# The mLSTM stage of a gated eight-layer block, rewritten with its gates on partitions and its work in units of two batches

## The chip, the cores and the metric

The kernel runs on 1 core of one Trainium2 chip. The metric is the device time of one execution in microseconds (us), the median of several runs. The core has five engines with queues of their own: TensorE (PE in the profile; PEld is its weight load), VectorE (DVE), ScalarE (ACT), GpSimd (POOL) and SyncE (SP, which issues the transfers). They wait for each other by semaphores.

## The reference, cut to what matters

The block has four gated pairs of an attention-like layer and a feed-forward layer; x holds 16 batches of 128 tokens of 128 features. The change lies in the third attention-like layer, an mLSTM cell with 4 heads of 32 features. Its q is the normalised x, its k and v are both the context:

```
ig = einsum('bsf,hf->bsh', concat(q, k, v), igate_w) + igate_b
fg = einsum('bsf,hf->bsh', concat(q, k, v), fgate_w) + fgate_b
cs = cumsum(log_sigmoid(fg)); cs_shift = [0, cs[:-1]]
log_D = where(causal, cs[s] - cs_shift[t], -inf) + ig[t]
max_log_D = max over t;  D = exp(log_D - max_log_D)
C = (qh . kh / sqrt(32)) * D
normaliser = maximum(abs(sum_t C), exp(-max_log_D))
h = (C / (normaliser + 1e-8)) @ vh
out = layernorm(h, per head) * (1 + out_w)
x = x + tanh(g_xattn[2]) * out
```

## The kernel before

All of x, the context and its transpose (ctxT) stay in SBUF. Layers run one after the other, each over four groups of four batches (GB = 4, NG = 4); each engine has its own program per layer (l2a_pe, l2a_dve, l2a_act, l2a_pool for this one), and the order on every engine is written out by hand. The stage before (l1f) ends with the update of group 3 on VectorE (line 316); it also prepares the normalised x of this stage's group 0. POOL works off the weights of the last layer there (lines 2002 to 2009) and then only computes one power per group (norm_pool, line 290).

For each group TensorE turns the normalised x (turn_pe, line 304), forms the gates as 128 tokens by 8 columns per batch (lines 1299, 1300), and, once VectorE and ScalarE have made log sigmoid of them, forms cumulative sums by two triangular matmuls (1305, 1306), turns the result into 16 rows (1308) and turns the running maximum back (1310). VectorE scans the running maximum (1206) and splits its negative into three bf16 terms (1208 to 1212), since they go through bf16 one-hot matmuls.

Then come the four heads (heads, products). For each head and four batches: a bf16 matmul that puts -1e30 on the future (1316), four one-hot matmuls that spread the maxima (1319), and four score matmuls of 32 rows (1323), all four of a head in the same 32 rows. ScalarE takes the exponent (1140, one instruction per batch, with a bias per key), VectorE multiplies scores and exponents for 512 columns (scaled, 1226), and TensorE multiplies by the values with a column of ones (1338, 33 columns). Scores and exponents have two banks each, so a head runs ahead of the next.

VectorE then divides by the normaliser (1246 to 1256), centres the result (1262 to 1264), squares it and sums (1265, 1266); ScalarE makes the deviation (1146, 1147); VectorE scales (1270, 1272) and updates x (316). In a turn of the loop this tail lies beside the first heads of the next group. The next stage (l2f) begins with a transpose of group 0 (1569), which waits for the update of the last group (begun).

Other lines named below belong to later stages: 1922 is the value product of the last attention layer (128 rows by 32 columns, four column groups), 1903 its scores (32 rows, four row groups, one bank each), 1893 its mask (bf16, 512 columns), 2020 POOL's product of 512 columns, 1405 ScalarE's copy of 512 columns out of PSUM. A float32 matmul stands in the profile as two instructions.

## Time and profile before

| | us |
|---|---|
| median of 3 runs | 910.28 (910.15 to 911.6) |
| the profiled execution | 912.23 |
| its span | 909.7 |
| TensorE busy | 635.5 (70%) |
| VectorE busy | 539.1 (59%) |
| ScalarE busy | 304.9 (34%) |
| POOL busy | 156.2 (17%) |

The span is the time between the first and the last instruction of the profiled execution. Busy shares are means over all eight layers; what one layer's change is worth has to be read in that layer's stretch. The chain of waits follows the work that ended last backwards from releaser to releaser. The granted clock is given as a share of 2.4 GHz: 0.50 is 1.2 GHz. Times in rows are counted from the span's start.

### The profile page before, as it was taken

To read this page: it belongs to the slowest core of one execution; us is meant where nothing else is said; L and a number is where in the kernel's file an instruction comes from. 1 tells how busy PE (TensorE), PEld (TensorE's weight loads), DVE (VectorE), ACT (ScalarE), POOL (GpSimd) and SP (SyncE) were. 2 spreads that over 40 slices of the span, in tenths; PEclk is the share of its full clock that TensorE was granted. 3 is DMA by queue.
4 is the path that set the end of the run, shared out by engine and by line. 5 is a ranking of instruction groups with operands and counts; after the bars stand their busy time and mean duration, and the time that the engine had idled before them with its cause. 6 is when DMAs were issued, how large, how long until landed. Compare 5 with 4: busy or idle time off the path is not lost.

```text
span 909.7 us, 11488 instructions
## 1 busy us (share of the span) xinstructions
PE 635.5 (70%) x3999; PEld 409.4 (45%) x3999; DVE 539.1 (59%) x1245; ACT 304.9 (34%) x687; POOL 156.2 (17%) x156
## 2 busy tenths in 40 slices
PE   2563820374442777775888986899988889888797
PEld 1442410341111433332777873466665555555454
DVE  2666588569996755652344465789874545444243
ACT  3221468500001343333332221454553344442311
POOL 1101600044440220223200000233331000000000
PEclk9876865677775987976555557899999999998889
DMA  9200000000000000000000000000000000000001
GB/s 372 108 0 0 1 1 0 0 0 1 0 0 0 0 0 0 0 1 0 1 0 0 0 1 0 1 1 2 1 2 1 1 1 2 1 1 1 1 0 47
DMA packets 2202, 12.52 MB, mean 14 GB/s; under 512 B 240, under 2 KB 624, under 8 KB 1008
## 3 DMA queue, kind: packets, MB, share of 16 engines
q1 hardware_dynamic: 2160, 11.96, 3.2%
q8 instruction: 27, 0.44, 0.2%
q14 instruction: 15, 0.12, 0.0%
HBM read 10.91 MB, written 1.05 MB: 13 GB/s over the span
## 4 chain that ended last, share of the span: by engine, by line
PE 36%; issue 34%; DVE 19%; POOL 6%; ACT 3%; DMA 1%; DVEq 0%; POOLq 0%; SPq 0%; ACTq 0%
PE bank L1323 4%; POOL area L780 3%; PE bank L1338 3%; PE bank L1563 3%; PE bank L1622 2%; PE bank L1593 2%; PE bank L713 2%; PE bank L701 2%; DVE xn L260 2%; PE bank L304 1%; DVE area L1826 1%; POOL area L915 1%; PE bank L1611 1%; PE bank L1893 1%; DMA area<-in_seq 1%
## 5 line engine op out<-in xcount | busy, mean ns | idle before, releaser
L290 POOL TENSOR_TENSOR rstd<-var,minus_half 128x4 f32<-128x4 f32 x28 | 30.2, 1077 | 451.3 <-DVE var L243 451.3
L1826 DVE TENSOR_REDUCE area<-bank 128x8 f32<-128x1024 f32 x32 | 38.9, 1221 | 70.1 <-PE bank L1903 70.1
L829 PE MATMUL bank<-area,pack 128*128 128x512 f32 x64 | 37.5, 751 | 36.2 <-POOL area L780 36.2
L304 PE MATMUL bank<-pack,xn 128*128 128x128 f32 x80 | 18.4, 372 | 57.6 <-DVE xn L260 22.8
L713 PE MATMUL bank<-area 128*128 128x128 f32 x96 | 14.9, 330 | 55.1 <-DVE area L679 55.1
L260 DVE TENSOR_SCALAR xn<-x_all,mean,rstd 128x128 f32<-128x128 f32 (+1 forms) x112 | 46.8, 480 | 4.7 <-POOL rstd L290 4.6
L310 ACT ACTIVATE area<-bank 128x512 f32<-128x512 f32 (+1 forms) x12 | 7.2, 596 | 123.5 <-PE bank L304 123.5
L1422 ACT ACTIVATE area<-bank,area 128x128 f32<-128x128 f32 x128 | 45.0, 377 | 8.1 <-DVE area L1458 8.1
L2020 POOL TENSOR_TENSOR area<-area 128x512 f32<-128x512 f32 x32 | 33.3, 1039 | 74.1 <-DVE area L1481 74.1
L304 PEld LDWEIGHTS bank<-pack,xn 128*128 128x128 f32 x80 | 12.3, 187 | 68.1 <-issue 36.1
L1807 ACT ACTIVATE area<-bank 128x1024 f32<-128x1024 f32 x32 | 31.0, 1021 | 31.2 <-PE bank L1913 31.2
L829 PEld LDWEIGHTS bank<-area,pack 128*128 128x128 f32 x64 | 15.3, 247 | 57.7 <-DVE area L798 33.9
L713 PEld LDWEIGHTS bank<-area 128*128 128x128 f32 x96 | 14.5, 244 | 56.1 <-DVE area L679 56.1
L915 POOL TENSOR_TENSOR area<-area 128x512 f32<-128x512 f32 x16 | 20.7, 1292 | 104.4 <-DVE area L974 97.7
L1025 PE MATMUL bank<-pack,area 128*128 128x512 f32 x64 | 38.4, 685 | 0.0
L1893 PE MATMUL bank<-c_mask,identb 128*128 128x512 bf16 x128 | 34.8, 396 | 1.9 <-ACT area L1791 1.9
L974 DVE TENSOR_TENSOR area<-area 128x512 f32<-128x512 f32 x32 | 21.3, 690 | 23.5 <-POOL area L915 12.8
L868 ACT ACTIVATE area<-bank 128x512 f32<-128x512 f32 x32 | 19.1, 597 | 45.5 <-PE bank L1025 26.7
L780 POOL TENSOR_TENSOR area<-ctx,k_rot 128x512 f32 (+1 forms) x32 | 33.8, 1092 | 0.0
L1323 PE MATMUL bank<-xnT,area 32*128 32x128 f32 x128 | 33.1, 436 | 0.0
L1140 ACT ACTIVATE area<-bank,area 128x128 f32<-128x128 f32 x64 | 18.2, 368 | 36.6 <-PE bank L1319 36.6
L1323 PEld LDWEIGHTS bank<-xnT,area 32*128 32x128 f32 x128 | 28.4, 323 | 3.1 <-issue 3.1
(342 smaller groups left out, 1591.1 us busy)
## 6 DMA issues: line engine op xcount, KB each, us to landing
pack<-in_pack SPq DMA_DIRECT2D x1, 1607.0 KB, 19.9
pack<-in_pack SPq DMA_DIRECT2D x1, 1276.5 KB, 16.4
pack<-in_pack SPq DMA_DIRECT2D x1, 1092.0 KB, 18.2
x_all<-in_x SPq DMA_DIRECT2D x1, 1024.0 KB, 5.0
area<-in_cell SPq DMA_DIRECT2D x1, 1024.0 KB, 7.4
area<-in_seq SPq DMA_DIRECT2D x1, 1024.0 KB, 9.4
ctxT<-in_ctxT SPq DMA_DIRECT2D x1, 1024.0 KB, 11.1
ctx<-in_ctx SPq DMA_DIRECT2D x1, 1024.0 KB, 13.2
```

What stands on the lines that cost most here:

```text
L260: last = dve.tensor_scalar(xn[:, b, :], group(x_all, i, b, 1), mean[:, b:b + 1], rstd[:, b:b + 1], ALU.subtract, ALU.mult)
L304: last = pe.transpose(by4(0)[:, b, :], src[:, b, :], W("ident"))
L713: last = pe.matmul(by4(1 + k)[:, b, :], q[:, c, b * 128:b * 128 + 128], f_wT[:, 6 + c, :], start=(c == 0), stop=(c == C0 - 1))
L780: pool.tensor_tensor(r_kv[:, n, :].rearrange("p (h e d) -> p h e d", h=8, e=DH8), l1a_half(v, n, True), l1a_half(k, n, False), ALU.mult).t ...
L829: pe.matmul(bank[n][:, :], W("causalT"), r_kv[:, n, :], start=True, stop=True)\
L1025: pe.matmul(bank[4 + m % 2][:, :], e_x1[:, b, :], W("l1_expertT", half * 512, 512), start=False, stop=True)\
L1323: mm = pe.matmul(by4(6 + h % 2)[:, b, :], m_kT[rows, b, :], xnT[rows, b, :], start=True, stop=True)
L1422: last = act.activation(t_p[b % 2][:, half, c, :], by4(2 * (b % 2) + half)[:, c, :], ACT.Exp, bias=t_nmax[b % 2][:, half, c:c + 1], accum_ ...
L1807: act.activation(c_e[b % 2][:, 2 * half:2 * half + 2, :], two(4 + 2 * half), ACT.Exp).then_inc(l3a_e, 1)
L1826: dve.tensor_reduce(most[:, 2 * half:2 * half + 2, :], two(2 * half).rearrange("p r (s k) -> p r s k", s=4), AX_X, ALU.max, negate=True).t ...
L1893: pe.matmul(by4(k + r), identb[:, :], c_mask[:, which, :].unsqueeze(1).to_broadcast([128, 4, S]), start=True, stop=False)
L2020: pool.tensor_tensor(p, p, bc(t_r[b % 2][:, half, :], C2, -S), ALU.mult).then_inc(l2f_p, 1)
```

## The change

The stage is written anew; the other layers keep their code. The gates now have their token axis on the columns and one row per batch and head: for head h, rows 32h to 32h+3 (keys) and 32h+4 to 32h+7 (queries) of a 128-row tile. They come from 64 matmuls per group (gates), whose weights are 32-column windows of a mostly zero tile (m_gw). The cumulative sum and the running maximum are two scans on VectorE (maxima). The exponent's argument is a matmul of 32 rows per head and batch over m_A (key terms, and ones for the queries) and m_V (one image per batch, made by ScalarE), on top of the future's -1e30, which 16 tiles of 32 by 32 put down. The work goes in eight units of two batches (u = 0 to 7); heads have banks 0 to 3, with exponents in the first half of a bank and scores in the second. Exponents are two ScalarE instructions of 512 columns per unit, their products with the scores two on VectorE. The values are centred beforehand (centred, on POOL), so that the result needs no centring; the variance is taken from ScalarE's squares, and one factor per row holds normaliser and deviation. POOL normalises x (normed_x) and adds the result to x (update). Loops are written out in place of hardware loops, and the stage's buffers lie at another place of the work area (from 12288 on). The one-hot tile, its clearing on POOL and its filling on ScalarE (l1a_act) go; l2f_pool no longer makes its first power, since normed_x does so earlier. The packed weights lose 28 columns net.

The diff, cut to its core; what it removes is printed above.

```diff
-        areas[0] = 0
+        areas[0] = 12288
+        NU, UB = B // 2, 2
+        m_gw = work(2 * 2 * H4, 35)
...
+            def forget(g):
+                act.wait_ge(l2a_gates_psum, g + 1)
+                ended(act.activation(m_l, bank[7][:, S:2 * S], ACT.Abs, bias=W("l2_gateb", 1, 1)))
+                ended(act.activation(m_l, m_l, ACT.Exp, scale=-1.0))
+                act.activation(m_l, m_l, ACT.Ln, bias=1.0).then_inc(l2a_log, 1)
+
+            def rows(g):
+                act.wait_ge(l2a_M, g + 1)
                 for b in range(GB):
+                    last = act.activation(m_V[g % 2][:, b, :], m_M, ACT.Identity, bias=W("l2_sel", 6 + b, 1),
+                                          scale=W("l2_sel", 2 + b, 1))
+                last.then_inc(l2a_V, 1)
+
...
+            def decay(u, half):
+                act.wait_ge(l2a_psum, u + 1)
+                heads = slice(2 * half, 2 * half + 2)
+                act.activation(m_d[:, heads, :], l2a_by_head(0)[:, heads, :], ACT.Exp).then_inc(l2a_d, 1)
+
+            def squares(u):
+                l2a_hv_done(act, u)
+                if u >= 1:
+                    act.wait_ge(l2a_var, 2 * u - 1)
+                act.activation(m_sq, l2a_hv(u)[:, :, 0:DH32], ACT.Square).then_inc(l2a_sq, 1)
+
...
+            turned_x(0)
+            forget(0)
+            rows(0)
             end(0)
+            for u in range(NU + 1):
+                g, odd = divmod(u, 2)
+                if u < NU:
+                    decay(u, 0)
+                    decay(u, 1)
+                if u >= 1:
+                    squares(u - 1)
+                if not odd and g + 1 < NG:
+                    turned_x(g + 1)
+                if odd and g + 1 < NG:
+                    rows(g + 1)
+                if u >= 1:
+                    deviation(u - 1)
+                if not odd and g + 1 < NG:
+                    forget(g + 1)
+                if odd and g + 1 < NG:
+                    end(g + 1)
             ended.straight_over()
 
         def l2a_dve(dve, ended):
...
+            def means(g):
+                ended(dve.tensor_reduce(m_mean[g % 2], group(ctx, g).rearrange("p (n d) -> p n d", d=DH32), AX_X, ALU.add))
+                dve.tensor_scalar(m_mean[g % 2], m_mean[g % 2], 1.0 / DH32, None, ALU.mult).then_inc(l2a_mean, 1)
+
+            def maxima(g):
+                dve.wait_ge(l2a_log, g + 1)
+                ended(dve.tensor_scalar(m_mn, bank[7][:, S:2 * S], W("l2_gateb", 1, 1), 0.0, ALU.add, ALU.min))
+                ended(dve.tensor_tensor_scan(m_cs[:, 1:], m_mn, m_l, 0.0, ALU.add, ALU.subtract))
+                ended(dve.scalar_tensor_tensor(m_a, bank[7][:, 0:S], W("l2_gateb", 0, 1), m_cs[:, 0:S], ALU.add, ALU.subtract))
+                dve.tensor_tensor_scan(m_M, m_zero, m_a, -BIG, ALU.add, ALU.max).then_inc(l2a_M, 1)
+                dve.tensor_scalar(m_A[g % 2], m_a, W("l2_sel", 0, 1), W("l2_sel", 1, 1), ALU.mult, ALU.add).then_inc(l2a_A, 1)
+                dve.wait_ge(l2a_M, g + 1)
+                dve.tensor_tensor(m_mm, m_cs[:, 1:], m_M, ALU.add).then_inc(l2a_mm, 1)
+
+            def weighted(u, half):
+                dve.wait_ge(l2a_d, 2 * u + half + 1)
+                if u >= 2:
+                    l2a_hv_done(dve, u - 2)
+                heads = slice(2 * half, 2 * half + 2)
+                dve.scalar_tensor_tensor(m_c[u % 2][:, heads, :], l2a_by_head(1)[:, heads, :], DH32 ** -0.5,
+                                         m_d[:, heads, :], ALU.mult, ALU.mult).then_inc(l2a_c, 1)
+
+            def variance(u):
+                g, half = divmod(u, 2)
+                dve.wait_ge(l2a_sq, u + 1)
                 dve.tensor_reduce(m_var, m_sq, AX_X, ALU.add).then_inc(l2a_var, 1)
+                if half == 0:
+                    dve.wait_ge(l2a_end, g + 1)
+                    ended(dve.tensor_scalar(m_end[g % 2], m_end[g % 2], MLSTM_EPS, None, ALU.add))
+                end = m_end[g % 2].rearrange("p h b -> p b h")[:, UB * half:UB * half + UB, :]
+                hv = l2a_hv(u)[:, :, DH32].rearrange("p (b h) -> p b h", b=UB)
+                den = m_den.rearrange("p (b h) -> p b h", b=UB)
+                ended(dve.tensor_scalar(den, hv, -1.0, MLSTM_EPS, ALU.mult, ALU.add))
+                ended(dve.scalar_tensor_tensor(den, hv, MLSTM_EPS, den, ALU.add, ALU.max))
+                ended(dve.tensor_tensor(den, den, end, ALU.max))
+                ended(dve.reciprocal(m_r, m_den))
+                dve.wait_ge(l2a_var, 2 * u + 1)
+                ended(dve.tensor_tensor(m_var, m_var, m_r, ALU.mult))
+                dve.tensor_tensor(m_var, m_var, m_r, ALU.mult).then_inc(l2a_var, 1)
+
+            def normed(u):
+                dve.wait_ge(l2a_rs, u + 1)
+                ended(dve.tensor_tensor(m_r, m_r, m_rs, ALU.mult))
+                if u >= 2:
+                    l2a_updated(dve, u - 2)
+                dve.tensor_tensor(m_t[u % 2], l2a_hv(u)[:, :, 0:DH32], bc(m_r, UB * H4, -DH32), ALU.mult).then_inc(l2a_t, 1)
+
+            means(0)
+            norm_stats_dve(dve, ended, L2A, 1)
+            maxima(0)
+            for u in range(NU + 1):
+                g, odd = divmod(u, 2)
+                if u < NU:
+                    weighted(u, 0)
+                    weighted(u, 1)
+                if odd and g + 1 < NG:
+                    maxima(g + 1)
+                if not odd and g + 1 < NG:
+                    means(g + 1)
+                if u >= 1:
+                    variance(u - 1)
+                    normed(u - 1)
+                if odd:
+                    then = (L2A, g + 2) if g + 2 < NG else (L2F, 0)
+                    if then[0] < layers and g + 2 <= NG:
+                        if then[0] == L2F:
+                            dve.wait_ge(x_updated, X0 + 4 * L2A + 1)
+                        norm_stats_dve(dve, ended, *then)
+            dve.wait_ge(x_updated, X0 + 4 * L2A + NG)
             ended.straight_over()
+
...
+        def l2a_pool(pool, ended):
+            def centred(g):
+                v = group(ctx, g).rearrange("p (n d) -> p n d", d=DH32)
+                pool.wait_ge(l2a_mean, g + 1)
+                pool.tensor_tensor(m_v[:, g * GB * H4:(g + 1) * GB * H4, 0:DH32], v, bc(m_mean[g % 2], GB * H4, -DH32), ALU.subtract)\
+                    .then_inc(l2a_v, 1)
+
+            def normed_x(l, i):
+                norm_pool(pool, l, i)
+                pool.wait_ge(ln_rstd, normed(l) + i + 1)
+                if i > 0:
+                    pool.wait_ge(xnT_psum, turned(l) + i)
+                for b in range(GB):
+                    last = pool.tensor_scalar(xn[:, b, :], group(x_all, i, b, 1), mean[:, b:b + 1], rstd[:, b:b + 1],
+                                              ALU.subtract, ALU.mult)
+                last.then_inc(xn_ready, 1)
+
+            def update(u):
+                pool.wait_ge(l2a_t, u + 1)
+                t = m_t[u % 2].rearrange("p n d -> p (n d)").rearrange("p (b d) -> p b d", b=UB)
+                ended(pool.tensor_tensor(t, t, m_scale.unsqueeze(1).to_broadcast([128, UB, D]), ALU.mult))
+                x = x_all[:, u * UB * D:(u + 1) * UB * D].rearrange("p (b d) -> p b d", b=UB)
+                pool.tensor_tensor(x, x, t, ALU.add).then_inc(l2a_unit if u % 2 == 0 else x_updated, 1)
+
+            centred(0)
+            pool.wait_ge(l2a_const, 1)
+            normed_x(L2A, 1)
+            for u in range(NU + 1):
+                g, odd = divmod(u, 2)
+                if u >= 2:
+                    update(u - 2)
+                if not odd and g + 1 < NG:
+                    centred(g + 1)
+                if odd:
+                    then = (L2A, g + 2) if g + 2 < NG else (L2F, 0)
+                    if then[0] < layers and g + 2 <= NG:
+                        if then[0] == L2F:
+                            pool.wait_ge(x_updated, X0 + 4 * L2A + 1)
+                        normed_x(*then)
+            update(NU - 1)
+            ended.straight_over()
 
         def l2a_pe(pe):
+            def turn_x(g):
+                pe.wait_ge(xn_ready, normed(L2A) + g + 1)
+                if g >= 1:
+                    pe.wait_ge(xnT_ready, turned(L2A) + g)
+                for b in range(GB):
+                    last = pe.transpose(by4(6)[:, b, :], xn[:, b, :], W("ident"))
+                last.then_inc(xnT_psum, 1)
+
+            def gates(g):
+                if g >= 1:
+                    pe.wait_ge(l2a_end, g)
+                for src in (1, 0):
+                    if src == 0:
+                        pe.wait_ge(xnT_ready, turned(L2A) + g + 1)
+                    for kind in range(2):
+                        for b in range(GB):
+                            for h in range(H4):
+                                last = pe.matmul(bank[7][32 * h:32 * h + 32, kind * S:(kind + 1) * S],
+                                                 m_gw[:, src * 2 * H4 + kind * H4 + h, 3 - b:35 - b],
+                                                 m_xT[g % 2][:, b, :] if src == 0 else group(ctxT, g, b, 1),
+                                                 start=(src == 1 and kind == 0 and b == 0),
+                                                 stop=(src == 0 and kind == 1 and b == GB - 1))
+                last.then_inc(l2a_gates_psum, 1)
+
...
+            def products(u):
+                g, half = divmod(u, 2)
+                if u >= 1:
+                    pe.wait_ge(l2a_c, 2 * u)
+                for h in range(H4):
+                    for c in range(4):
+                        r = (c + h) % 4
+                        pe.matmul(bank[h][32 * c:32 * c + 32, 0:UB * S].rearrange("p (b s) -> p b s", b=UB),
+                                  identb[32 * r:32 * r + 32, 32 * r:32 * r + 32],
+                                  m_future[32 * r:32 * r + 32, 96 - 32 * c:224 - 32 * c].unsqueeze(1).to_broadcast([32, UB, S]),
+                                  start=True, stop=False)
+                if half == 0:
+                    pe.wait_ge(l2a_A, g + 1)
+                    pe.wait_ge(l2a_V, g + 1)
+                for k in range(UB):
+                    b = UB * half + k
+                    for h in range(H4):
+                        rows = slice(32 * h, 32 * h + 32)
+                        pe.matmul(bank[h][:, k * S:(k + 1) * S], m_A[g % 2][rows, :], m_V[g % 2][rows, b, :],
+                                  start=False, stop=(k == UB - 1))
+                for k in range(UB):
+                    b = UB * half + k
+                    for h in range(H4):
+                        rows = slice(32 * h, 32 * h + 32)
+                        last = pe.matmul(bank[h][:, (UB + k) * S:(UB + k + 1) * S], group(ctxT, g, b, 1)[rows, :],
+                                         m_xT[g % 2][rows, b, :], start=True, stop=True)
+                last.then_inc(l2a_psum, 1)
+
+            def values(u):
+                g, half = divmod(u, 2)
+                pe.wait_ge(l2a_c, 2 * u + 2)
+                if half == 0:
+                    pe.wait_ge(l2a_v, g + 1)
+                if u >= 2:
+                    pe.wait_ge(l2a_t, u - 1)
+                for k in range(UB):
+                    b = UB * half + k
+                    for h in range(H4):
+                        last = pe.matmul(l2a_hv(u)[:, k * H4 + h, :], m_c[u % 2][:, h, k * S:(k + 1) * S],
+                                         m_v[:, (g * GB + b) * H4 + h, :], start=True, stop=True)
+                last.then_inc(l2a_h if half == 0 else y_ready, 1)
+
...
+            turn_x(0)
+            gates(0)
+            turn_m(0)
+            for u in range(NU + 1):
+                g, odd = divmod(u, 2)
+                if u < NU:
+                    products(u)
+                if u >= 1:
+                    values(u - 1)
+                if not odd and g + 1 < NG:
+                    turn_x(g + 1)
+                    gates(g + 1)
+                if odd and g + 1 < NG:
+                    turn_m(g + 1)
```

## Rows read from the trace of the kernel before

**Rows 1.** The page, its first line.

```profile
span 909.7 us, 11488 instructions
```

**Rows 2.** The chain of waits, 425 to 570 us: start, us, what.

```profile
429.13 0.76 DVE x_all L316
...
470.69 2.00 PE bank L1323 x8
...
499.47 2.00 PE bank L1323 x8
...
546.17 7.99 issue
554.17 1.10 PE bank L1569 x4
```

**Rows 3.** Busy time by stage: one turn, with the granted clock (PEclk).

```profile
470.70:499.50 28.80, 25.30 (x112) 21.62 (x112) 14.43 (x46) 8.71 (x27) 1.01 (x1) 0.50 0.00 0
```

**Rows 4.** Groups by line and form, 432 to 553 us: busy us, mean ns.

```profile
L1323 PE MATMUL bank<-xnT,area 32*128 32x128 f32 x128 | 33.1, 436 | 0.0
L1338 PE MATMUL bank<-area 128*128 128x33 f32 x128 | 29.8, 403 | 0.0
...
L1262 DVE TENSOR_REDUCE area<-area 128x16 f32<-128x512 f32 x4 | 2.7, 686 | 0.1
...
L1206 DVE TENSOR_TENSOR_SCAN area<-area,bank 16x128 f32<-16x128 f32 x4 | 1.6, 407 | 0.6 <-PE bank L1308 0.5
...
L1252 DVE TENSOR_SCALAR area<-area 128x16 f32<-128x16 f32 x4 | 0.7, 174 | 0.1
```

**Rows 5.** Instructions in order of time, end of the stage: start, us, engine, line.

```profile
551.37 0.21 ACT L1146 ACTIVATE area<-area 128x16 f32<-128x16 f32 x1 [9.57 <-DVE area L1266]
...
551.86 0.69 DVE L1270 TENSOR_TENSOR area<-area 128x512 f32<-128x512 f32 x1 [0.53 <-ACT area L1147]
```

**Rows 6.** Instructions in order of time, one turn, 474 to 504 us.

```profile
477.95 0.87 DVE L252 BATCH_NORM_STATS2 stats<-x_all 128x6 f32 x4 [0.55 <-DVE x_all L316]
...
478.48 1.14 ACT L1140 ACTIVATE area<-bank,area 128x128 f32<-128x128 f32 x4 [0.68 <-PE bank L1319]
...
479.72 1.01 POOL L290 TENSOR_TENSOR rstd<-var,minus_half 128x4 f32<-128x4 f32 x1 [28.82 <-DVE var L243]
...
481.11 1.11 DVE L260 TENSOR_SCALAR xn<-x_all,mean,rstd 128x128 f32 x4
...
490.29 3.60 PE L1338 MATMUL bank<-area 128*128 128x33 f32 x16
```

**Rows 7.** Groups by line and form, POOL.

```profile
L2020 POOL TENSOR_TENSOR area<-area 128x512 f32<-128x512 f32 x32 | 33.3, 1039 | 74.1 <-DVE area L1481 74.1
```

**Rows 8.** TensorE's instructions in order of time, last attention stage and after.

```profile
840.20 1.08 PE L1922 MATMUL bank<-area 128*32 128x128 f32 x32
841.21 1.04 PE L1893 MATMUL bank<-c_mask,identb 128*128 128x512 bf16 x4
...
844.23 1.17 PE L1903 MATMUL bank<-area 32*128 32x128 f32 x32
...
849.51 1.94 PE L1922 MATMUL bank<-area 128*32 128x128 f32 x32
...
862.66 1.06 PE L304 MATMUL bank<-pack,xn 128*128 128x128 f32 x4
```

**Rows 9.** Busy time by stage: three short stretches, with granted clock.

```profile
559.00:560.00 1.00, 1.00 (x3) 0.38 (x2) 0.51 (x1) 0.00 (x0) 0.00 (x0) 1.00 0.00 0
574.00:576.00 2.00, 1.89 (x12) 1.59 (x14) 0.00 (x0) 0.77 (x3) 0.00 (x0) 0.50 0.00 0
849.00:851.00 2.00, 2.00 (x32) 1.67 (x34) 0.95 (x2) 0.00 (x0) 0.00 (x0) 0.50 0.00 0
```

**Rows 10.** Instructions in order of time, 538 to 582 us: TensorE after a wait.

```profile
574.11 1.09 PE L1569 MATMUL bank<-pack,xn 128*128 128x128 f32 x4 [3.94 <-DVE xn L260]
```

**Rows 11.** Groups by line and form, ScalarE.

```profile
L1405 ACT ACTIVATE area<-bank 128x512 f32<-128x512 f32 x28 | 16.7, 598 | 37.6 <-PE bank L1563 28.3 <-PE bank L1561 9.4
```

292 lines of the change are left out of this document (59 added, 233 removed).

## The prediction

> **What bounds the kernel now.** I read the page first: span 909.7 us [rows 1]. The profiled execution took 912.23 us, so 2.5 us lie around the span, and it stands 1.95 us above the median of 910.28; the sum below is made in the span, and its gain is taken off the median.
>
> The chain of waits comes next: the last update of the stage before ends at 429.89, the same group of four products starts at 470.69 and at 499.47, so a turn over four batches takes 28.78 us, and the next stage's first transpose starts at 554.17 [rows 2]. The stage costs 554.2 - 429.9 = 124.3 us. The table by stage says which engine that is: in one turn TensorE is busy 25.3 of 28.8 us, VectorE 14.4, ScalarE 8.7, and the granted clock is 0.50, the lower level of 1.2 GHz, although the engine hardly stops [rows 3]. The groups by line say why TensorE needs so long: 128 score instructions of 32 rows at 0.25 us (2.00 us for eight, one row group after another) and 128 value instructions of 33 columns at 0.23 us [rows 2, 4]. So the stage is bound by TensorE at half clock, and each turn ends in a VectorE tail that TensorE sees only at the end: 7.99 us [rows 2].
>
> **The change part by part.** It keeps the mathematics and replaces the stage. It removes per group the three-term bias products, the gate matmuls of 8 columns, two cumulative-sum matmuls and VectorE's centring. It adds 64 gate matmuls (128 instructions) per group in four column groups, and per unit of two batches 16 bf16 identity tiles, 16 float matmuls in four row groups, and the same 8 value matmuls per two batches as before.
>
> The new cycle runs over two units (one group). I follow it from T, the moment VectorE has weighted the odd unit.
>
> 1. VectorE, maxima of the next group: scan 0.41 [rows 4] twice, four more operations of 128 columns at some 0.25 (between the 0.17 of 16 columns and the scan), some 0.2 of steps: 2.0. The maximum itself is there at T+1.45.
> 2. Variance and norm of the unit before: a reduction of 256 columns at 0.43 (between the 0.17 of 16 columns and the 0.69 of 512 [rows 4]), seven small ones at 0.21 with their step, 0.49 for the round through ScalarE [rows 5], and 0.65 for the last two: 3.1 in all.
> 3. Statistics of the group after next: 1.77 from the first to POOL's start, then POOL's power 1.01 [rows 6]. That makes 2.8.
> 4. Normalising moves from VectorE to POOL. No row has POOL do it. VectorE's four take 1.11 [rows 6]; POOL's 512-column product takes 1.04 [rows 7], and twice that is the upper bound. Taken: 1.2 (1.1 to 2.1), nearest to VectorE's row, since the column count is the same.
> So xn is ready at T+9.1.
> 5. TensorE: transposes 1.06 at the lower clock [rows 8]; with the handoff 1.2.
> 6. Gates: the same shape stands in the last attention stage, 32 instructions of 128 rows by 32 columns in four column groups, 1.08 us at full clock and 1.94 at half [rows 8, 9]. Four times that: 4.3 or 7.8. Which clock? In the trace the clock is 0.50 from 574.0, where TensorE starts after 3.94 us of waiting [rows 9, 10], and 1.00 at 559.0, inside the work that began at 554.17 [rows 2, 9]. Here TensorE waits some 1 to 4 us for xn (the odd unit's values end between T+5.6 at full and T+8.5 at half clock), so I take the transposes and half of the gates at the lower level and the rest at the upper: 3.9 + 2.1 = 6.0.
> 7. Products of the odd unit, behind the gates in the queue: exponents and scores are 32 instructions in four row groups, 1.17 [rows 8]. The 16 identity tiles have no row. If four run at a time, a quarter of sixteen 256-column passes, each half of the 0.26 per 512 columns [rows 8]: 0.5. If one after the other: 2.1. Taken 0.5, since the nearest rows, row groups and column groups, both run four at a time. Sum 1.65.
> 8. ScalarE's exponent of 512 columns 0.60 [rows 11], then two VectorE products of 0.69, the second exponent hidden under the first: 2.1.
> A group: 9.1 + 1.2 + 6.0 + 1.65 + 2.1 = 20.0 us, against 28.78.
>
> At the identity tiles the trace has no case in which different row groups write one bank: the scores have a bank per row group [rows 8]. The Trainium skill, TensorEngine Tiling (Array Packing), section Gotcha 1: PSUM Pressure, says that different row tiles cannot access one bank at the same time, and the change lets four row groups write one bank in turn; by that rule the tiles would run singly, and the sum below would be 878 us in place of 873.
>
> What is hidden, and by what: the even unit (products after ScalarE's four row images at T+2.7, weighting at T+8.3) and the odd unit's values, 3.60 us per 16 at half clock [rows 6], lie beside steps 1 to 4, the even unit's values beside steps 8 and 1; uncovered, the values would cost 8 x 3.6. POOL's centring (1.04) and updates lie beside the gates. The 16 one-hot rows and the DMA's 28 fewer columns at the start cost and give nothing, behind the input loads. ScalarE's squares have no row; taken as a copy.
>
> What waits newly, and what stands behind it: TensorE's transposes wait for POOL's xn, and behind them stand the gates, the odd unit's products and the even unit's values, for which ScalarE and VectorE wait in turn. VectorE's norm waits for ScalarE's deviation (0.49, in step 2), and behind it stand the statistics, so POOL. ScalarE's row images wait for VectorE's maximum, with only the deviation behind them, which comes due 2 us later; its transposed copy waits for TensorE, with a deviation behind it that VectorE needs no earlier. POOL's update waits for the norm of a unit back, which is done before.
>
> **Fill.** VectorE's preparation grows by a 560-column clearing and six small operations, from 0.6 to some 1.9 us (estimate, 0.6 to 2.5): 431.8. Transposes 1.1, gates 6.0, three exponent-type operations 1.0, maximum 1.45, four row images 1.2 (four of 128 columns take 1.14 [rows 6]), first products 1.6; then, queued at once behind them, transposes and gates of group 1, 7.2, products 1.65, and 2.1: first T = 455.1. **Two groups** more: 495.1. **Tail.** From the last T: 6.9 of VectorE, weighting to 8.3, last products to 10.0, VectorE's variance of the unit before, last weighting to 12.75, two more variances (one waits for the values), then POOL's two half-size operations 1.3: 20.3 at full clock, 23.4 at half; taken 22. The next stage starts at 517.1 in place of 554.2: 37.1 us less. The forecast is 912.2 - 37.1 = 875.1 for an execution like the profiled, 873 for the median.
>
> **The rivals.**
> Half clock throughout: the stage has it now with TensorE at 25.3 of 28.8 [rows 3], and new waits of 1 to 4 us help it. Gates 7.8, products 3.0: a group 23.2, first T 460.6, tail 23.4, start 530: 886 us. Against it: the rows of column groups rise to full clock elsewhere.
> Full clock throughout: gates 4.3, transposes 0.6: a group 17.9, first T 450.4, start 506.5: 863. Against it: the 3.94 us row.
> Identity tiles one at a time: 1.45 more in each of four odd units, the even units covered by step 2: 878.
> Slower: the four column groups of the gates do not overlap, because all four stream the same columns and accumulate eight deep into one bank, which the rows of the last stage do not do. At the 0.25 us of today's scores [rows 2] a group's 128 instructions take 32 us in place of 7.8, and four bursts lie on the path: 886 + 97 = 983. It is slower than now from 13.8 us a burst, 108 ns an instruction, on; the row shows 34 to 61 [rows 8].
> No change: only by several of these at once.
>
> **How the numbers follow.** Forecast 0.50, half clock 0.18, full clock 0.12, identity tiles 0.12, slower 0.05, no change 0.03. The predicted time is the likeliest's, 873. The range begins at full clock, 863, less 1.3 for a shorter preparation and 3 for VectorE's small operations at the 0.15 of the statistics (six between 478.82 and 479.72 [rows 6]) instead of 0.21: 858. It ends at half clock, 886, plus 2.7 for POOL's upper bound in three groups, 0.6 for a longer preparation and 4 for a third of the singly running tiles at that clock (4 x 2.9): 893. Left out are the gates in sequence and worse mixtures. Faster by over 0.2% (about what a measurement of this kernel can tell from no change, 1.8 us): 0.92; within it 0.03; slower 0.05.
>
> **What the changed profile would show.** Gate instructions some 34 ns apart in the second half of a burst and 61 in the first, with the granted clock rising inside it; a period of about 20 us between two bursts; before each burst TensorE waiting for POOL's xn, not for its own work; VectorE without long waits between the odd weighting and the statistics; the first transpose of the next stage near 517. The prediction is wrong if a burst exceeds 8 us, if TensorE and not the chain through VectorE and POOL ends the wait ahead of the gates, or if POOL's normalising takes over 2 us.

## The result, and the profile after

The changed kernel takes 879.09 us (median of four executions, 878.91 to 880.28) against 910.28 (910.15 to 911.6): a ratio of 0.9657, 95% interval 0.964 to 0.9674. The forecast was 873.0, with 858 to 893 as its range. Line numbers below are those of the changed kernel, unless an experiment moves them by a few.

The page of the changed kernel, first line, busy time, and the granted clock in 40 slices:

```profile
span 877.1 us, 12497 instructions
...
PE 602.9 (69%) x4599; PEld 382.3 (44%) x4599; DVE 529.2 (60%) x1234; ACT 292.9 (33%) x652; POOL 182.4 (21%) x191
...
PEclk9776875577775789778676658999997999999799
```

The span is 32.6 us shorter than in [rows 1]. TensorE's busy time falls from 635.5 to 602.9 us, with 600 more instructions; where the time went is read from the instructions in order of time. These are the first transposes of the stage, then one group from the weighting of one odd unit to that of the next (start, us, engine, line, operation, out and in, count, idle time before and who ended it):

```profile
431.28 1.09 PE L1310 MATMUL bank<-pack,xn 128*128 128x128 f32 x4 [4.03 <-DVE area L1183]
...
451.84 1.29 DVE L1204 SCALAR_TENSOR_TENSOR area<-bank,area 128x512 f32<-128x512 f32 x2 [5.48 <-ACT area L1135]
...
455.18 0.48 PE L1331 MATMUL bank<-pack,area 128*128 128x128 f32 x1 [2.14 <-DVE area L1197]
...
455.59 0.44 PE L1340 MATMUL bank<-area,identb 32*32 32x256 bf16 x16
...
458.54 3.62 PE L1371 MATMUL bank<-area 128*128 128x33 f32 x16
...
459.62 1.03 POOL L287 TENSOR_TENSOR rstd<-var,minus_half 128x4 f32<-128x4 f32 x1 [12.13 <-DVE var L240]
...
460.76 3.13 POOL L1275 TENSOR_SCALAR xn<-x_all,mean,rstd 128x128 f32<-128x128 f32 x4
...
463.95 1.12 PE L1310 MATMUL bank<-pack,xn 128*128 128x128 f32 x4 [1.78 <-POOL xn L1275]
...
465.00 3.50 PE L1322 MATMUL bank<-ctxT,area 128*32 128x128 f32 x64
...
468.32 1.92 PE L1322 MATMUL bank<-area 128*32 128x128 f32 x64
470.17 0.33 PE L1340 MATMUL bank<-area,identb 32*32 32x256 bf16 x16
...
472.30 1.29 DVE L1204 SCALAR_TENSOR_TENSOR area<-bank,area 128x512 f32<-128x512 f32 x2 [5.49 <-ACT area L1135]
```

A group takes 472.30 - 451.84 = 20.46 us, and the next one 20.47 (its weighting starts at 492.77). In between, TensorE waits twice for more than 1 us: 2.14 us for the maxima, 1.78 us for POOL's xn. The table by stretches gives its clock meanwhile (us, TensorE's busy time, granted clock, DMA share, GB/s):

```profile
453.00:457.00 4.00, 1.37 (x26) 0.70 0.00 0
457.00:461.00 4.00, 4.00 (x44) 0.50 0.03 6
461.00:465.00 4.00, 2.21 (x11) 0.50 0.00 0
465.00:469.00 4.00, 4.00 (x93) 0.60 0.00 0
469.00:473.00 4.00, 4.00 (x109) 1.00 0.02 4
```

So the clock is at its lower level, 1.2 GHz, from behind the first wait until inside the gates. The 64 gate instructions of the burst's first half take 3.50 us, the 64 of its second half 1.92.

The stage runs from the end of the last update before it, 428.04, to the next stage's first transpose, 517.36: 89.3 us in place of 124.3 [rows 2], 35.0 less. It begins 1.85 us earlier than before. Ahead of it the change takes out only the one-hot tile and 28 columns of weights, and over all traces below, which share that code, the edge lies between 428.0 and 430.7, so the 1.85 us are no more than the scatter. After the stage 359.7 us remain in place of 355.5. Of these 4.2 us, 3.7 arise in the last attention stage, which the change does not edit: from the start of the last update ahead of it to the start of its own last, 660.42 to 830.37, it takes 169.95 us against 166.29. 35.0 + 1.85 - 4.2 = 32.6, the span's gain.

### The profile page after: what moved, and what is told of

Same layout as the page of the kernel before. It is cut to its first block, busy times and chain, and to the rows that moved or that the text cites. A ratio compares the mean times of both kernels' runs of the same rounds, so it can differ in the third digit from the quotient of the medians.

```text
span 877.1 us, 12497 instructions
## 1 busy us (share of the span) xinstructions
PE 602.9 (69%) x4599; PEld 382.3 (44%) x4599; DVE 529.2 (60%) x1234; ACT 292.9 (33%) x652; POOL 182.4 (21%) x191
## 4 chain that ended last, share of the span: by engine, by line
issue 38%; PE 30%; DVE 20%; POOL 7%; ACT 3%; DMA 1%; DVEq 0%; POOLq 0%; SPq 0%; ACTq 0%
POOL area L777 3%; PE bank L1605 3%; PE bank L1664 2%; PE bank L1635 2%; PE bank L710 2%; PE bank L698 2%; DVE xn L257 2%; DVE area L1868 1%; POOL area L912 1%; PE bank L1653 1%; PE bank L1371 1%; PE bank L1935 1%; PE bank L1322 1%; DMA area<-in_seq 1%; PE bank L1642 1%
## 5 line engine op out<-in xcount | busy, mean ns | idle before, releaser
L301 PE MATMUL bank<-pack,xn 128*128 128x128 f32 x64 | 14.0, 358 | 55.7 <-DVE xn L257 22.8
L1464 ACT ACTIVATE area<-bank,area 128x128 f32<-128x128 f32 x128 | 45.1, 377 | 8.1 <-DVE area L1500 8.1
L307 ACT ACTIVATE area<-bank 128x512 f32<-128x512 f32 (+1 forms) x8 | 4.8, 595 | 123.2 <-PE bank L301 123.2
L257 DVE TENSOR_SCALAR xn<-x_all,mean,rstd 128x128 f32<-128x128 f32 (+1 forms) x96 | 42.5, 504 | 4.7 <-POOL rstd L287 4.6
L301 PEld LDWEIGHTS bank<-pack,xn 128*128 128x128 f32 x64 | 9.4, 180 | 64.9 <-issue 33.4
L865 ACT ACTIVATE area<-bank 128x512 f32<-128x512 f32 x32 | 19.1, 597 | 45.5 <-PE bank L1022 26.6
L1447 ACT ACTIVATE area<-bank 128x512 f32<-128x512 f32 x28 | 16.7, 597 | 38.0 <-PE bank L1605 28.7
L313 DVE SCALAR_TENSOR_TENSOR x_all<-bank,tg,x_all 128x512 f32 (+1 forms) x16 | 12.0, 751 | 28.2 <-PE bank L710 11.5
L1464 ACT ACTIVATION_READ_ACCUMULATOR area<-bank,area 128x1 f32 x128 | 27.8, 217 | 0.0
```

The lines of the kernel that those rows point to most:

```text
L257: last = dve.tensor_scalar(xn[:, b, :], group(x_all, i, b, 1), mean[:, b:b + 1], rstd[:, b:b + 1], ALU.subtract, ALU.mult)
L1464: last = act.activation(t_p[b % 2][:, half, c, :], by4(2 * (b % 2) + half)[:, c, :], ACT.Exp, bias=t_nmax[b % 2][:, half, c:c + 1], accum_ ...
```

## The experiments

The edits are against the changed kernel. This table sums up what the traces of all runs show. "Start" is the end of the last update ahead of the mLSTM stage; "stage" runs from there to the next stage's first transpose; "groups" are the times between the weightings of units 1, 3 and 5, the odd units; "attention" is the last attention stage, from update to update as above; "kernel" is the median of the timed executions, or the only execution (*). Each trace is one execution.

| run | start | stage | groups | attention | kernel |
|---|---|---|---|---|---|
| the change | 428.04 | 89.3 | 20.46, 20.47 | 169.95 | 879.09 |
| e1_xn_vector | 429.38 | 88.1 | 19.83, 20.15 | 169.72 | 878.99 |
| e2_by_head | 430.42 | 107.1 | 25.32, 24.68 | 165.24 | 894.62* |
| e3_ctx_first | 428.71 | 90.6 | 19.65, 21.30 | 164.69 | 873.96 |
| e4_stats_early | 430.71 | 85.8 | 17.77, 19.41 | 169.93 | 877.23 |
| e5_hold | 428.46 | 81.0 | 18.46, 18.44 | 167.01 | 871.99 |
| e6_early_hold | 430.18 | 72.1 | 14.37, 14.36 | 169.91 | 858.77 |
| e7_hold_l3a | 430.31 | 88.8 | 21.33, 20.90 | 166.13 | 876.77 |
| e8_all | 428.40 | 72.2 | 14.36, 14.36 | 166.07 | 855.88 |
| e9_tiles_by_bank | 428.82 | 88.9 | 21.35, 20.93 | 169.64 | 879.54* |
| e12_tiles_same | 428.20 | 90.6 | 20.63, 20.55 | 165.22 | 875.70* |
| e10_prep_alone | 429.97 | 99.3 | 20.37, 20.42 | 169.95 | 890.80* |
| e11_best | 428.54 | 68.8 | 13.97, 14.14 | 166.07 | 854.78 |

Read it by the stage first. The last attention stage takes either some 170 or 164.7 to 167 us, with or without an edit near it, so the kernel's time alone would mislead by up to 5 us. The groups scatter too. Run 7 leaves the mLSTM stage as it is in the change, and its groups take 21.33 and 20.90 us, with the same waits:

```profile
464.40 1.12 PE L1310 MATMUL bank<-pack,xn 128*128 128x128 f32 x4 [1.79 <-POOL xn L1275]
465.45 3.64 PE L1322 MATMUL bank<-ctxT,area 128*32 128x128 f32 x64
468.86 2.68 PE L1322 MATMUL bank<-area 128*32 128x128 f32 x64
```

The second half of the burst takes 2.68 us here and 1.92 in the change: the clock rises later inside it. So a difference of up to 0.9 us in one group says nothing about an edit.

My theory of the result: the group's cycle runs through VectorE and POOL to xn, as predicted; POOL's normalising cost 2 us more than forecast, the gates less; and what keeps the group at 20.5 us is the lower clock that follows TensorE's two waits. The rivals: gates that do not overlap, identity tiles that go singly, VectorE as the bound.

**1. Normalising on VectorE again.**

```diff
 def normed_x(l, i):   # POOL: norm_pool(pool, l, i) alone is left
-    for b in range(GB): pool.tensor_scalar(xn[:, b, :], ...)
 def normed_x(l, i):   # VectorE, called behind the even unit's weighting
+    dve.wait_ge(xnT_psum, turned(l) + i)
+    norm_apply_dve(dve, l, i)
```

> Edit against the changed kernel: VectorE normalises x again (behind the even unit's weighting), POOL keeps only the power. Theory A (POOL's 3.14 us lie on the path, against some 1.1 us on VectorE): xn is ready about 2 us earlier, TensorE's wait of 1.78 us ahead of the transposes goes, and the period from gates to gates falls from 20.46 to about 18.7 us in two groups; the kernel takes about 875.5 us in place of 879.1. Rival B (TensorE's own values and its clock end the wait, or VectorE's 1.1 us come back in the norm behind it): period 20.2 to 20.6, 879 us. Rival C: the clock stays up because TensorE no longer stops, gates in 4.3 us in place of 5.2: period below 18, 873 us or less.

Measured: 878.99 us, ratio to before 0.9651 (0.9619 to 0.9683), no difference from the change, as rival B said; the stage is 1.2 us shorter, and the groups, 19.83 and 20.15, lie between theory A and rival B. The instructions in order of time:

```profile
461.67 0.73 POOL L1282 TENSOR_TENSOR area<-area 128x256 f32<-128x256 f32 x1
461.81 1.90 DVE L257 TENSOR_SCALAR xn<-x_all,mean,rstd 128x128 f32<-128x128 f32 x4
...
463.76 1.11 PE L1310 MATMUL bank<-pack,xn 128*128 128x128 f32 x4 [0.54 <-DVE xn L257]
464.81 3.64 PE L1322 MATMUL bank<-ctxT,area 128*32 128x128 f32 x64
468.22 2.45 PE L1322 MATMUL bank<-area 128*32 128x128 f32 x64
```

VectorE's four take 1.90 us here beside POOL's updates, against 1.11 in [rows 6]. TensorE's wait still falls from 1.78 to 0.54, so theory A is right about what ends it. But the gates take 5.9 us in place of 5.2, since the clock rises later inside the burst (second half 2.45 us), and of the 1.24 us that xn gains the groups keep 0.6 and 0.3. Whether the earlier start is the cause of the later rise is not shown: run 7 has a later rise without any edit here.

**2. Gates head by head.**

```diff
-    for b in range(GB):
-        for h in range(H4):
+    for h in range(H4):
+        for b in range(GB):
             last = pe.matmul(bank[7][32 * h:32 * h + 32, ...], ...)
```

> Edit against the changed kernel: the gates' 128 instructions of a group go head by head (four batches in one column group, then the next group) in place of batch by batch. Theory A (the burst is short because four neighbouring instructions in four column groups run beside one another): each instruction now waits for the one before, some 0.13 (full clock) to 0.25 us (half) each by the scores of the kernel before, a burst takes 16 to 32 us in place of 5.2, and four bursts make the kernel 40 to 105 us longer: 920 to 985. Rival B (an instruction of 32 columns is short by itself, whatever its group): 5 to 6 us a burst and 879 us.

Measured: 894.62 in one execution, a stage 17.8 us longer, groups longer by 4.9 and 4.2. The two halves of a burst, as they run one column group after another; the second is wholly at the upper clock (1.00 from 482 to 490 us):

```profile
476.06 6.03 PE L1322 MATMUL bank<-ctxT,area 128*32 128x128 f32 x61
...
482.18 3.98 PE L1322 MATMUL bank<-area 128*32 128x128 f32 x61
```

Neighbours in different column groups do run beside each other: 61 instructions take 3.98 us here, 64 take 1.92 in the change at the same clock. But it is a factor of two, not the four or more that theory A had, and the burst is 10.1 us, not 16 to 32.

**3. The context half of the gates ahead of the transposes.**

```diff
-    turn_x(g + 1)
-    gates(g + 1)
+    gates(g + 1, 1)
+    turn_x(g + 1)
+    gates(g + 1, 0)
```

> Edit against the changed kernel: the 64 gate instructions on the context go ahead of the transposes of xn, in the time in which TensorE waits for POOL. Theory A (xn ends the wait): 1.78 us of it are filled; behind xn stand 1.05 us of transposes and 64 gates (1.9 us at full, 3.5 us at half clock) in place of 128; the period falls from 20.46 to 18.5 to 19 us, the kernel to 874 to 876. Rival B (the context half runs at half clock, 3.5 us, and pushes the transposes back by the 1.7 us that do not fit, with no clock gained): period about 20.2, 878.5 us.

Measured: 873.96 us, ratio 0.9592 (0.9557 to 0.9627). That is the number theory A asked for, and not for its reason: the stage is 1.3 us longer, not shorter, and the groups take 19.65 and 21.30, 20.5 in the mean. All of the trace's gain lies in the last attention stage, 164.7 us in place of 170, which this edit does not touch. In the stage, rival B fits; the burst of the longer group:

```profile
483.72 3.64 PE L1322 MATMUL bank<-ctxT,area 128*32 128x128 f32 x64
487.29 1.12 PE L1310 MATMUL bank<-pack,xn 128*128 128x128 f32 x4
489.09 3.60 PE L1322 MATMUL bank<-area 128*32 128x128 f32 x64 [0.69 <-ACT area L1112]
```

The wait for xn is filled, at half clock, by 3.64 us of work that pushes the transposes back; and between the transposes and the other half TensorE now waits 0.69 us for ScalarE's copy, which the context half used to cover.

**4. Statistics a unit earlier.**

```diff
-    if odd:
+    if not odd:
         then = (L2A, g + 2) if g + 2 < NG else (L2F, 0)
...
+            dve.wait_ge(xn_ready, normed_(L2A) + g + 2)
             norm_stats_dve(dve, ended, *then)
```

The same condition moves on POOL, which then also waits for the transposes of the group before ahead of the next stage's first xn.

> Edit against the changed kernel: statistics, power and normalising of the group after next move from behind the odd unit to behind the even unit, where VectorE waits 5.5 us for the odd unit's exponents. Theory A (xn ends TensorE's wait): the transposes start as soon as the even products and the odd values are through, 1.78 us earlier; period 18.7 us, kernel 875.5. If TensorE without the wait also comes to the upper clock earlier, 18 us and 874. Rival B (VectorE's 1.8 us of statistics push the odd unit's weighting, or the wait passes to another engine): period 20 or more, 878 to 881 us.

Measured: 877.23 us, ratio 0.962 (0.9581 to 0.9658). The stage is 3.5 us shorter, twice theory A's 1.78, and the groups are 17.77 and 19.41, below those of every trace that leaves this stage's order alone. The kernel's time does not show it: it is 1.9 us below the change, theory A had 3.6, and the two intervals overlap. TensorE no longer waits for xn:

```profile
461.00 3.62 PE L1373 MATMUL bank<-area 128*128 128x33 f32 x16
464.43 1.09 PE L1312 MATMUL bank<-pack,xn 128*128 128x128 f32 x4
```

So POOL's xn did end the wait, and having it early is worth about 1.9 us a group in the mean of the two. The values and much of the gates still run at the lower clock, behind the wait for the maxima (2.14 to 2.77 us in this trace).

**5 and 6. Holding the clock.** In the places where it waits TensorE gets identity products that nobody reads, written into the bank of xn's transposes between its uses; 5 does this alone, 6 together with the earlier statistics (then with none ahead of the transposes).

```diff
+def hold(n):
+    for _ in range(n):
+        pe.matmul(by4(6)[:, 0, :], W("ident"), W("ident"), start=True, stop=True)
 def turn_m(g):
+    hold(12)
     pe.wait_ge(l2a_mm, g + 1)
...
     if half == 0:
+        hold(3)
         pe.wait_ge(l2a_A, g + 1)
...
+        hold(18 if g else 0)    # run 5 only
         turn_x(g + 1)
```

> Edit against the changed kernel: while TensorE waits in the mLSTM stage it runs identity products of 128 columns that nobody reads: 12 ahead of the turn of the maxima, 3 ahead of the exponents of an even unit, 18 ahead of the transposes of xn (0.16 us each at the upper clock, 0.26 at the lower). Theory A (the lower clock follows TensorE's waits): the granted clock stays at 1.00 from one group to the next, the gates take 3.9 us in place of 5.2, the transposes 0.66 in place of 1.05; the period falls from 20.46 to about 18.7 us, the kernel to 874 to 875. Rival B (the clock falls anyway, so the extra instructions run at 0.26 us and push the transposes back): period 20.5 to 23, kernel 879 to 885.

> Edit against the changed kernel: the statistics of the group after next in the even unit, and the first two sets of the identity products that nobody reads (12 and 3), with none ahead of the transposes, for which TensorE then does not wait. Theory A (xn and the clock are the two things that keep the period at 20.46): 15 to 16.5 us a group, the stage 12 to 15 us shorter, kernel 865 to 868. Rival B (VectorE's 13 us of work per group and its order end the wait instead): period 17 to 18, kernel 870 to 873. Rival C (the clock falls anyway): as the early statistics alone, 877.

Measured: 871.99 us (0.9548, 0.9507 to 0.9589) and 858.77 us (0.942, 0.9393 to 0.9446). Theory A both times, both faster than it said. One stretch of each by the table by stretches, run 5 first; the columns after the length are the busy times of PE, PEld, DVE, ACT and POOL, then the clock:

```profile
461.00:465.00 4.00, 4.00 (x117) 3.83 (x119) 1.15 (x2) 0.91 (x3) 3.36 (x5) 1.00 0.02 4
```

```profile
461.00:465.00 4.00, 4.00 (x147) 3.58 (x145) 3.24 (x14) 1.27 (x5) 1.05 (x1) 1.00 0.02 4
```

In both the seven stretches of 4 us from 453 to 481 have a clock of 1.00. Run 5's groups take 18.45 us: the prediction's rival of full clock had 17.9. In run 6 the groups go to 14.36, below both ends of the expectation, and the stage to 72.1. The two edits give more together (17.2 us of stage) than the sum of each (8.3 and 3.5). My reading, which no run tests by itself: with xn early, TensorE's own chain sets the cycle, and that chain is what the lower clock lengthens. Run 5's kernel time understates its edit: its trace loses 4 us in the stage behind, which takes 147.0 us from the first transpose to the last update against 142.5 to 143.8 in all other traces, at a granted clock of 0.61 from 629 to 637 us. An unread product took 0.24 us, not the 0.16 of my text (that was a transpose), so 12 of them end late: the turn of the maxima starts 3.8 us after the weighting's start in run 6 (452.58 to 456.38), 3.34 in the change.

**7 and 8. The last attention stage.** The same identity products, ahead of and behind its first scores; 8 has this and run 6's edits.

```diff
+for _ in range(10): pe.matmul(by4(5)[:, 0, :], W("ident"), W("ident"), start=True, stop=True)
 scores(0)
+for _ in range(14): pe.matmul(by4(5)[:, 0, :], W("ident"), W("ident"), start=True, stop=True)
```

> Edit against the changed kernel: nothing in the mLSTM stage; in the opening of the last attention stage, which the change does not touch, 10 identity products that nobody reads ahead of the first scores and 14 behind them, where TensorE waits 1.93 and 2.58 us. Theory A (the 3.7 us that this stage takes more than in the kernel before are a fall of the clock in those waits): its first update comes 30 to 30.5 us after the last update of the stage before, in place of 33.74, and the kernel takes 875 to 876. Rival B (the clock falls wherever the work stands at that moment, or the time is lost in something else): 33 us or more and 879; then the fall shows in another step of this stage.

> Early statistics, identity products in the mLSTM stage's waits and in the opening of the last attention stage, together. Theory A (each of the three takes its own time away): the sum, 862 to 865 us. Rival B (the clock's falls only move to a later place): 868 to 873.

Measured: 876.77 us (0.962, 0.9602 to 0.9638) and 855.88 us (0.9389, 0.9367 to 0.9411). The opening of that stage, first in the change, then in run 7:

```profile
668.61 1.04 PE L1935 MATMUL bank<-c_mask,identb 128*128 128x512 bf16 x4 [1.93 <-ACT area L1833]
669.58 2.09 PE L1945 MATMUL bank<-area 32*128 32x128 f32 x32
```

```profile
671.77 1.17 PE L1945 MATMUL bank<-area 32*128 32x128 f32 x32
```

The same 32 scores take 2.09 us behind the wait of 1.93 in the change, 1.17 in run 7. The first update comes 30.84 us after the last one ahead of the stage in place of 33.74, and the stage takes 166.1 us: theory A, a little short of its 30 to 30.5 and of its 875 to 876. But runs 2, 3 and 12, with no edit there, have 165 us too. Run 3:

```profile
670.38 1.04 PE L1938 MATMUL bank<-c_mask,identb 128*128 128x512 bf16 x4 [1.93 <-ACT area L1836]
671.35 1.17 PE L1948 MATMUL bank<-area 32*128 32x128 f32 x32
```

Whether the clock falls in that wait changes from trace to trace, and the opening, from that last update to the stage's first, follows it in all of them: 30.2 us where the clock stays up without an edit (runs 2, 3, 12), 30.84 with the unread products (runs 7, 8, 11), 31.6 and 31.8 where it falls only in the second wait (the kernel before, run 5), 33.7 where it falls in the first (the change and runs 1, 4, 6, 9, 10). So the products keep the clock up and cost 0.66 us themselves. In the traces, run 8's attention stage is 3.8 us shorter than run 6's, as run 7's is against the change. By the medians run 8 is 2.9 us below run 6, which fits theory A, but their executions overlap (854.2 to 858.3 and 856.7 to 863.7). Its number, 862 to 865, was too high because run 6 had already gone below its own.

**9 and 12. The identity tiles.**

```diff
-    r = (c + h) % 4
+    r = h    # run 9: a bank is written from one row group
+    r = c    # run 12: four pairs of row and column group, each used four times
```

> Edit against the changed kernel: the four identity tiles of a bank all come from the row group of that bank's number, so that no bank is written by two row groups. Theory A (tiles of different row groups write one bank without waiting for each other): the 16 tiles take 0.26 to 0.33 us as now and the kernel 879, give or take the 3 us by which one look can differ. Rival B (sharing the bank costs something): the sixteen are shorter, 0.1 to 0.2 us, or the exponents behind them start earlier, by up to 0.2 us a unit.

> Edit against the changed kernel: tile c of every bank comes from row group c, so that only four pairs of row group and column group are used, each four times. Theory A (the sixteen run beside one another because they are sixteen different pairs; four at a time would be the 0.5 us of the prediction): 0.5 us for sixteen at the upper clock in place of 0.26, 1 us at the lower. Rival B (tiles are held by nothing but their issue): 0.26 to 0.33 us again. Kernel 879 to 882 either way, one look.

A set of run 9, then two of run 12, the first at the upper clock:

```profile
470.09 0.33 PE L1340 MATMUL bank<-area,identb 32*32 32x256 bf16 x16
```

```profile
449.93 0.62 PE L1340 MATMUL bank<-area,identb 32*32 32x256 bf16 x16
...
456.10 1.04 PE L1340 MATMUL bank<-area,identb 32*32 32x256 bf16 x16
```

Run 9: 0.33 us, as in the change, so four row groups writing one bank cost nothing here, where the four tiles of a bank write different partitions. Run 12: 0.62 at the upper clock and 1.04 at the lower, in place of 0.33 and 0.44. In the change, then, more than four of the sixteen run at a time: four at a time would be 0.5 us by the 0.26 of 512 columns in [rows 8], and run 12, with four pairs, takes 0.62. Theory A in both.

**10. The preparation without POOL beside it.** POOL's scaling of the last stage's weights waits for the end of VectorE's preparation.

```diff
 pool.wait_ge(l3f_sum, 1)
+pool.wait_ge(l2a_const, 1)
```

> Edit against the changed kernel: POOL's six scalings of the last stage's weights wait until VectorE has ended the mLSTM stage's preparation; they then stand ahead of POOL's normalising of the second group. Theory A (VectorE's preparation is slowed by what POOL runs beside it): the two 128-column products take 0.2 to 0.3 us each in place of 0.63, the 224-column copy 0.2 to 0.35 in place of 0.65, and the first transposes come 2.0 to 2.3 us after the last update in place of 3.24; the first weighting of the odd unit may come later all the same, since xn of the second group does. Rival B (these instructions are slow by themselves): 3.2 us as now.

The change first, then run 10 (POOL does not run until 432.13):

```profile
428.91 1.51 POOL L2051 TENSOR_SCALAR pack<-pack 128x512 f32<-128x512 f32 x1
...
429.00 0.65 DVE L1178 CAST area<-pack 128x224 bf16<-128x224 f32 x1
...
429.88 0.63 DVE L1182 TENSOR_SCALAR area<-pack 128x128 f32<-128x128 f32 x1
430.40 0.69 POOL L2049 TENSOR_SCALAR pack<-pack,g_sum 128x512 f32<-128x512 f32 x1
430.54 0.64 DVE L1183 TENSOR_SCALAR area<-area,tg 128x128 f32<-128x128 f32 x1
```

```profile
430.93 0.23 DVE L1178 CAST area<-pack 128x224 bf16<-128x224 f32 x1
...
431.38 0.22 DVE L1182 TENSOR_SCALAR area<-pack 128x128 f32<-128x128 f32 x1
431.63 0.29 DVE L1183 TENSOR_SCALAR area<-area,tg 128x128 f32<-128x128 f32 x1
...
432.02 1.09 PE L1310 MATMUL bank<-pack,xn 128*128 128x128 f32 x4 [2.84 <-DVE area L1183]
```

Theory A: the first transposes come 2.05 us after the update in place of 3.24. The kernel is longer (890.8 in one execution), since the second group's xn stands behind those scalings on POOL and TensorE waits 11.00 us for it; that was the price of the test, and it hits another place.

**11. The parts that helped, together.** Run 8's edits, 9 in place of 12 products ahead of the turn of the maxima, 6 in the wait for the preparation, 3 ahead of the last values.

```diff
+begun(pe, L2A, 0)
+hold(6)
 pe.wait_ge(l2a_const, 1)
-begun(pe, L2A, 0)
...
 def turn_m(g):
-    hold(12)
+    hold(9)
...
+if u == NU: hold(3)
 if u >= 1: values(u - 1)
```

> The three parts that took time away (early statistics, unread identity products in the mLSTM stage's waits, and in the opening of the last attention stage), with 9 in place of 12 ahead of the turn of the maxima, where the 12 ended 0.45 us late, and two more sets: 6 in the wait for the preparation, 3 ahead of the last values. Theory A: the period goes from 14.36 to 13.9 us, the first group's gates from 6.4 to 4 us and the last values from 3.58 to 2 us; 851 to 854 us. Rival B (VectorE's own 13 us of work hold the period, the two new sets do not hold the clock): 855 to 857, as without them.

Measured: 854.78 us, ratio to before 0.9376 (0.9355 to 0.9398). It beats both kernels: 24.3 us below the change by the medians. Against run 8 only the stage tells (68.8 us for 72.2); the medians differ by 1.1 us, less than run 8's executions do among themselves. Theory A fits the groups roughly (13.97, 14.14 for 13.9) and the last values:

```profile
432.37 2.99 PE L1324 MATMUL bank<-ctxT,area 128*32 128x128 f32 x64
435.19 1.92 PE L1324 MATMUL bank<-area 128*32 128x128 f32 x64
...
490.04 1.97 PE L1379 MATMUL bank<-area 128*128 128x33 f32 x16
```

The last values take 1.97 us in place of 3.58 in run 8. The first group's gates take 4.7 us, where I expected 4: the six products there run at the lower clock themselves (2.90 us), and it rises only inside the gates. Traces without these six have 4.5 to 6.2 us for the same gates, so that they help is not shown. The kernel's 854.78 lies between theory A's range and rival B's.

## Why the prediction was right, and where it was off

The likeliest case came about: the cycle runs from the weighting through VectorE's maxima, norm and statistics to POOL's xn, then through TensorE to the next weighting, with the gates half at either clock. Against its steps, for one group:

| step | predicted | measured |
|---|---|---|
| 1 to 3, maxima to the end of POOL's power | 7.9 | 7.5 |
| 4, POOL's normalising, with the handoff | 1.2 | 3.2 |
| 5, transposes and handoff | 1.2 | 1.1 |
| 6, gates | 6.0 | 5.2 |
| 7, products of the odd unit | 1.65 | 1.4 |
| 8, exponent and weighting | 2.1 | 2.0 |
| sum | 20.0 | 20.46 |

That the sum is off by only 0.4 us is partly luck: 2 us too little in step 4 are nearly made up by too much in the others. Nor is 20.46 fixed: run 7, with the same code in this stage, has 21.33 and 20.90.

**Step 4 is the term that failed.** "Taken: 1.2 (1.1 to 2.1), nearest to VectorE's row, since the column count is the same" was wrong beyond its own upper bound: POOL takes 0.79 to 0.97 us for each 128 columns, 0.80 in the median of all sixteen, 3.13 for the four of the group above. This is past one of the prediction's own signs of being wrong ("if POOL's normalising takes over 2 us"). The column count was the wrong likeness, and so was the bound: POOL's product of 512 columns in one instruction [rows 7] says little about four instructions with two numbers per partition. Run 4, which moves the statistics and the power along with it, shows what late xn costs on the path, 1.9 us a group; run 1 shows that VectorE in its place does not take the 1.1 of its row either, but 1.90 beside POOL's updates.

**Step 6** was too high by 0.8. The mixture of clocks, assumed half and half, came about in this trace (granted clock 0.50 from 465 to 468 us, 1.00 from 469); the price was some 10% too high at either clock (3.50 for 3.9, 1.92 for 2.1). That the rise falls between the halves is luck: run 7 has 3.64 and 2.68. **Step 7:** the identity tiles take 0.26 us to the next product, half of the 0.5 taken, since more than four go at a time (run 12). Its ground, that row groups and column groups "both run four at a time", is not what run 2 shows of column groups: 30 ns an instruction in the change against 65 one group after another, a factor of two. The rival with tiles one at a time falls; its price was 1.45 us a unit, where its own terms, 2.1 less 0.5, give 1.6, so 879 in place of 878. The Trainium skill, TensorEngine Tiling (Array Packing), section Gotcha 1: PSUM Pressure, says that different row tiles cannot access one bank at the same time. This trace and run 9 do not agree: the sixteen take 0.33 us whether a bank is shared by four row groups or not.

**Fill and tail.** The first weighting was due 25.2 us after the stage's start and ended after 25.1, by two errors that cancel: the preparation took 3.24 us, not 1.9 (beyond its 2.5), and the first gates 4.5, not 6.0. Run 10 gives the cause of the first: VectorE beside POOL. With POOL away it is 2.05. The tail took 23.3 us, not 22; from 497 us on it ran at the lower clock, for which the prediction had 23.4. The stage as a whole: 35.0 us less, predicted 37.1.

**What the sum did not hold at all** is the last attention stage, 3.7 us longer without an edit. The miss of 6 us in the median is made up of 2.1 in the stage, 4.2 behind it, and 2.1 because the profiled execution stood 1.95 above the median before and 0.15 below it after; the earlier start and 0.7 us less outside the span go the other way. The clock in the two waits of the attention stage's opening goes with its length in every trace, and run 7 removes the loss by unread products in these waits; the runs without an edit there show that either course occurs. Why a given kernel takes the one or the other in most of its executions stays open; I only know that it is not the instructions of that stage, which are the same.

**The rivals.** Full clock throughout is what run 5 makes of the groups: 18.45 us each, where the rival had 17.9. Its stage of 81.0 us is longer than the rival's 76.6 (429.9 to 506.5), as the first gates and the end of the tail still run at the lower clock there. Half clock throughout fell with the second half of every burst. The slower rival, gates that do not overlap, fell with the first trace; run 2 shows that its price was wrong too. Even in turn a burst takes 10.1 us, below the 13.8 from which it would have decided: 0.25 us for a score of 32 rows was no likeness for an instruction of 32 columns.

**What stays open.** Apart from the normalising (run 1), no run takes a part of the rewrite back to its old form. The trace shows where the stage's time goes now; how the 35 us divide among the gates on partitions, the units of two batches, the centring ahead and the loops written out is not shown.

## What to carry to other kernels

Where an operation moves to another engine, price it by that engine's rows of the same kind of instruction, or keep the bound wide; columns alone don't carry over. Where TensorE waits about 2 us in each turn of a loop, as here, price the work behind the wait at the lower clock too, and try both shortening the wait and filling it: here these gave 3.5 and 8.3 us of the stage, and both together 17.2. Compare stages, not kernels, when unedited stages scatter, and look for the scatter of the same code in the stage itself: run 3 had the right total for a reason that its own stage denies, and run 7 has groups up to 0.9 us longer without an edit.

## What the runs showed of the hardware that I had not expected

- VectorE's small products take two to three times as long beside POOL: 0.63 and 0.64 us for 128 columns, in place of 0.22 and 0.29 (run 10). The Trainium skill, SBUF — State Buffer, section Who interferes with whom, has VectorE in its fast modes and POOL share one pair of ports, held for a whole instruction while the other waits. The trace agrees for two of the three slow instructions of the preparation, which end 0.09 us after POOL's (430.51 and 431.18 against 430.42 and 431.09); the first, 429.00 to 429.65, ends 0.77 us ahead of the POOL instruction beside it.
- In the groups of the changed kernel TensorE's clock is at 1.2 GHz from behind its wait of 2.14 us until inside the gates, and where in a burst it rises differs between executions of the same code (second halves of 1.92 to 2.68 us, change and run 7). Instructions whose result nobody reads, put into the waits, keep 2.4 GHz from group to group (1.00 from 453 to 481 us in runs 5 and 6).
- Sixteen 32x32 tiles of different row and column groups take 0.33 us, but 0.62 when only four pairs are used (upper clock, run 12).
- The same unedited stage takes 164.7 to 167 or 169.6 to 170 us, by whether the clock falls in the first wait of its opening (1.93 us in each case).
